# Two sequences of a turn, in lockstep or one step apart

## What was changed

In each phase a sequence's work is cut in two threads: `front` (l0x, l0f and l1x up to its queries) and `back` (the rest of l1x, and l1f) in phase 1, `l2x` and `rest` (l2f, l3x) in phase 2. Sequence 1 runs one thread behind sequence 0: while one is in its second thread the other is in its first, also across turns (sequence 0 of the next turn begins while sequence 1 of this one is in its second thread). On every engine the two threads are Python generators cut by `yield` into pieces, and `weave` merges the pieces into one instruction stream when the kernel is built, in the order of a table of times, `PACE`. Semaphores are now one per sequence instead of one per pair, and VectorE's waits on its own earlier results (`Chain`) are counted per sequence too. Operations, tiles and shapes stay as they were.

```diff
+PACE = dict(
...
+    pe=dict(
+        back=(2.03, 3.08, 5.87, 18.45, 19.3, 21.78, 22.32, 23.31, 27.91, 29.9, 30.44, 32.44, 34.37, 34.91, 36.91,
+            37.92, 39.86, 41.8, 48.38, 49.92, 52.94, 54.85, 56.76, 58.67, 60.65, 65.84, 69.57, 71.09, 84.92,
+            85.45, 86.74, 87.28, 88.27, 97.06, 99.06, 99.6, 102, 103.94, 104.48, 106.47, 107.49, 109.43, 114.39),
+        front=(0, 5.22, 8.98, 14.16, 15.21, 16.16, 17.15, 18.11, 18.99, 20.29, 21.11, 24.3, 26.55, 48.86, 51.92,
+            75.7, 80.04, 81.06, 86.44, 89.26, 91.23, 93.14, 95.15),
+        rest=(0, 10.83, 11.96, 14.03, 18.63, 22.54, 38.69),
+        l2x=(0.99, 5.88, 7.01, 8.8, 15.95, 16.52, 23.52, 24.09, 25.08, 26.68, 27.25, 28.26, 31.86, 32.43, 33.42,
+            37.13, 37.7, 38.99, 40.93, 41.5, 42.49, 43.82, 44.38, 46.7, 47.27, 48.31, 49.67, 50.74),
+    ),
...
+)
+def weave(eng, *threads):
+
+    due = [[PACE[eng][name], 0, thread] for name, thread in threads]
+    for d in due:
+        next(d[2], None)
+    while due:
+        d = min(due, key=lambda d: d[0][d[1]])
+        d[1] += 1
+        if next(d[2], "over") == "over":
+            due.remove(d)
...
+        def staggered(eng, name, first, a, second, b):
+
+            weave(name, (a, first(0, 0)))
+            with eng.Fori(0, TURNS - 1) as i:
+                j = (i + 1, -1)
+                weave(name, (b, second(i, 0)), (a, first(j, 1)))
+                weave(name, (b, second(j, 1)), (a, first((i, 1), 0)))
+            weave(name, (b, second(TURNS - 1, 0)), (a, first(TURNS - 1, 1)))
+            weave(name, (b, second(TURNS - 1, 1)))
...
-            def turn_rows(i, part, event_in, src, bk, event_out):
-
-                for p in RP:
-                    pe.wait_ge(s(event_in), at(i, 1, 0, p))
-                    for c in range(DC):
-                        ins = pe.transpose(PB[p][bk][:, c * P:(c + 1) * P], src(W[p])[:, c * P:(c + 1) * P], ident[:])
-                    ins.then_inc(s(event_out), 1)
...
+            def turn(i, p, rows, src, bk):
+                pe.wait_ge(st("rows_ready", p), rows_nth(i, rows))
+                for c in range(DC):
+                    ins = pe.transpose(PB[p][bk][:, c * P:(c + 1) * P], src[:, c * P:(c + 1) * P], ident[:])
+                ins.then_inc(st("rows_turned", p), 1)
...
+            def front(i, p):
+                yield from l0(i, p)
+                yield from gqa_in(i, p, "l1x", wq1, wk1, wv1, W[p].ct)
+
+            def back(i, p):
+                w = W[p]
+                yield from gqa_out(i, p, "l1x", wo1)
+                yield from gqa_in(i, p, "l1f", wqf, wkf, wvf, w.hT)
+                yield from gqa_out(i, p, "l1f", wof)
+                yield
+                turn(i, p, "l1f_xn", w.h0, 1)
+
+            staggered(pe, "pe", front, "front", back, "back")
...
-            with pe.Fori(0, TURNS) as i:
-                l2x(i)
-                l3x_states(i)
-                l2f(i)
-                l3x(i)
+            staggered(pe, "pe", l2x, "l2x", rest, "rest")
```

## The program it belongs to

```python
x = x + L0_xattn(layernorm(x), ctx, mask, ...)   # l0x: 16 heads of 16, clipped scores, softmax, layernorm of the result
x = x + L0_ffn(layernorm(x), ...)                # l0f: layernorm, block-quantised 256 -> 1024, gelu, quantised -> 256
x = x + L1_xattn(layernorm(x), ctx, ...)         # l1x: 16 query heads of 128, 4 key heads, rms-normed q and k
x = x + L1_ffn(layernorm(x), ...)                # l1f: causal attention with rotary q and k, then a mixture of 32 experts, top 4
x = x + L2_xattn(layernorm(x), ctx, ctx, ...)    # l2x: 32 heads of 8
x = x + L2_ffn(layernorm(x), ...)                # l2f: 256 -> 1024, relu -> 256
x = x + L3_xattn(layernorm(x), ctx, ...)         # l3x: mean of a decaying scan over ctx is added, layernorm
x = x + L3_ffn(layernorm(x), ...)                # mixture of 16 experts, top 2
```

## Where the time went without the edit

| what | value |
|---|---|
| time, median of 3 runs | 1800.98 us (1797.88 to 1803.11) |
| span of the profiled execution | 1799.9 us |
| TensorE (PE) busy | 1422.1 us, 79% |
| VectorE (DVE) busy | 1140.9 us, 63% |
| ScalarE (ACT) busy | 585.9 us, 33% |
| GpSimd (POOL) busy | 352.1 us, 20% |
| mean granted TensorE clock | 0.859 |

### Its profile

The page is one execution under the profiler, slowest core; times in us unless marked ns, Lnnn a source line. Parts: engine busy times, 40 slices in busy tenths (PEclk is TensorE's granted clock), DMA queues, the critical chain, the costliest instruction groups (busy, mean ns, idle before and its releaser), DMA issues.

```text
span 1799.9 us, 22417 instructions
## 1 busy us (share of the span) xinstructions
PE 1422.1 (79%) x7032; PEld 1097.8 (61%) x7032; DVE 1140.9 (63%) x2672; ACT 585.9 (33%) x1743; POOL 352.1 (20%) x276
## 2 busy tenths in 40 slices
PE   3567885687856878658887999999868687786998
PEld 2436564364633646426566888887656566575887
DVE  6575645746457564575637777777657474736777
ACT  1135331353312624126152233222515151421222
POOL 1020010100011100101006445451101010205541
PEclk9689895898967999679987999998878787886999
DMA  9200000000000000000008111101000000000110
GB/s 312 98 7 1 1 1 0 6 0 0 1 0 6 0 0 1 0 0 0 0 18 205 51 45 44 52 17 44 1 7 0 6 0 6 0 0 27 44 35 23
DMA packets 59363, 47.68 MB, mean 26 GB/s; under 512 B 6896, under 2 KB 56465, under 8 KB 58673
## 3 DMA queue, kind: packets, MB, share of 16 engines
q1 hardware_dynamic: 59312, 47.16, 8.8%
HBM read 46.09 MB, written 1.05 MB: 26 GB/s over the span
## 4 chain that ended last, share of the span: by engine, by line
issue 71%; PE 20%; POOL 6%; DVE 2%; POOLq 0%; ACT 0%; DVEq 0%
PE bank L503 20%; POOL pairs L436 2%; POOL pairs L434 1%; POOL pairs L414 1%; POOL pairs L408 1%; POOL parts L445 0%; DVE arena L1509 0%; DVE parts L1541 0%; DVE arena L1505 0%; DVE arena L1503 0%; DVE pairs L1531 0%; ACT parts L897 0%; DVE x_sb L1551 0%; POOLq L431 0%; DVE arena L1495 0%
## 5 line engine op out<-in xcount | busy, mean ns | idle before, releaser
L503 PE MATMUL bank<-parts 128*128 128x512 f32 (+1 forms) x2400 | 428.9, 342 | 19.2 <-DVE arena L1519 13.5
L503 PEld LDWEIGHTS bank<-parts 128*128 128x128 f32 x2400 | 376.5, 193 | 71.5 <-DVE arena L1519 14.3
L503 PE MATMUL bank<-pairs 128*128 128x8 f32 (+3 forms) x1600 | 349.9, 370 | 33.3 <-DVE pairs L408 16.7
L503 PEld LDWEIGHTS bank<-pairs 128*128 128x128 f32 x1600 | 246.4, 226 | 119.2 <-issue 98.9
L897 ACT ACTIVATE pairs<-bank 128x512 f32<-128x512 f32 (+4 forms) x264 | 132.5, 541 | 480.0 <-PE bank L503 200.5
L436 POOL TENSOR_TENSOR pairs<-pairs,neg_half 128x1 f32<-128x1 f32 x104 | 56.5, 560 | 1134.0 <-DVE pairs L1146 1134.0
L503 PE MATMUL bank<-arena,pairs 128*128 128x512 f32 (+3 forms) x640 | 236.7, 534 | 7.2 <-ACT pairs L897 5.1
L503 PEld LDWEIGHTS bank<-arena,pairs 128*128 128x128 f32 (+1 forms) x640 | 125.4, 200 | 108.2 <-issue 84.3
L1551 DVE SCALAR_TENSOR_TENSOR x_sb<-bank,arena,x_sb 128x256 f32<-128x256 f32 x400 | 165.8, 476 | 21.0 <-PE bank L503 19.6
L445 POOL TENSOR_TENSOR parts<-arena,ones 128x768 fp32r<-128x768 f32 x50 | 93.5, 1871 | 200.6 <-PE bank L503 193.6
L511 PE MATMUL bank<-ident,pairs 128*128 128x128 f32 x144 | 36.3, 367 | 116.9 <-DVE pairs L1154 111.9
(11 more groups left out here) (156 smaller groups left out, 1698.8 us busy)
## 6 DMA issues: line engine op xcount, KB each, us to landing
arena<-L_ffn_weg SPq DMA_DIRECT2D x32, 128.0 KB, 2.1
arena<-L_ffn_weu SPq DMA_DIRECT2D x32, 128.0 KB, 2.3
arena<-L_ffn_wed SPq DMA_DIRECT2D x32, 128.0 KB, 2.3
arena<-L_ffn_W SPq DMA_DIRECT2D x2, 1024.0 KB, 6.0
arena<-ctx SPq DMA_DIRECT2D x16, 128.0 KB, 2.1
arena<-L_xattn_Wq SPq DMA_DIRECT2D x1, 2048.0 KB, 13.4
arena<-L_xattn_Wo SPq DMA_DIRECT2D x1, 2048.0 KB, 17.6
arena<-L_ffn_wq SPq DMA_DIRECT2D x1, 2048.0 KB, 10.9
```

The lines of the kernel that those rows point to most:

```text
L503: ins = pe.matmul(o, l, r, start=(k == 0), stop=(k == len(pairs) - 1))
```

## Measured

The kernel now needs 2.2% more time.

The changed kernel takes 1840.72 us (median; 1834.98 to 1842.41) against 1802.05 us of the kernel before measured beside it: a ratio of 1.0217, 95% interval 1.0193 to 1.0241. It is slower by 2.2%. The profiled execution is the fastest of its four, 1834.98 us.

A forecast was written before the change was run, and what follows sets the result against it. It took the chain of one back, TensorE work plus waits its partner no longer hides, to set phase 1's step; -44 us in phase 1 and +29 in phase 2 made -15, with a steadier clock 1783 us, 1715 to 1850 in 8 of 10 cases.

The forecast's parts named there:

- 44 us less in phase 1: Phase 1: 62 + 7 x 102 + 80 = 856 us staggered, against 4 x 225 = 900 in lockstep.
- 29 more: Phase 2: steps of 46 us with ends of 40 and 32, 394 us staggered against 365 in lockstep.
- A little more for a steadier clock: Whole kernel: a small further gain beyond the sum of -15 us, given no size of its own.
- Phase 2's step: Phase 2, l2x beside the other sequence's rest: 46 us, over a floor of about 36 us.
- A step: Phase 1, one back beside the other sequence's front in a fixed order: 102 us, over a TensorE floor of 82.
- the first front alone: Start of phase 1, a front with no partner: 62 us.
- the last back alone: End of phase 1, a back with no partner: 80 us.
- The ends: Lone first and last threads: 62 and 80 us in phase 1, 40 and 32 us in phase 2.
- Slower by contention: Backs lengthened by contention: steps of 112 and 50 us, phases 926 and 422, kernel about 1884; slower in all 0.36.

## Looking back

### Why the prediction was wrong

The forecast was 1783 us, faster with a chance of 0.55: 44 us less in phase 1, 29 more in phase 2, and a little off for a steadier clock. The kernel became slower, to 1840.7 us; that time lies inside the stated range of 1715 to 1850, but on the other side of the kernel before. Phase 1 gave back 18.5 us of the 44, and phase 2 cost 52.5 in place of 29.

**The main cause.** Phase 2 grew from 377.5 to 430.0 us, more than twice what phase 1 gave back (18.5 us). Most of it is TensorE's clock. The mean granted clock of the phase fell from 0.81 to 0.75, and the same 1632 matmuls took 45.5 us longer. With idle matmuls, whose results nothing reads, put into the gaps of the staggered phase, its clock rose to 0.92, the phase fell to 384.9 us and the kernel to 1790.6 us, 0.6% faster than before the change. The same idle matmuls took only 8 us off the lockstep phase (369.3 us at 0.93). By the difference, some 37 of the 52.5 us belong to the clock that the stagger lost; this is an estimate, which takes it that the idle matmuls cost both orders alike (68.0 and 63.3 us of TensorE). The 15.6 us that remain at an equal clock are about the price of the ends (25 us in the changed kernel, at its lower clock): there a staggered step took 46.2 us and lockstep's half turn 46.1.

Which gaps let the clock fall stays open. Laid over the other sequence's norms, l2x's matmuls come in thin stretches (busy 2.3 of 4 us), and behind one of them the granted clock stood at half (0.50) and ten products took 3.42 us instead of 1.82. It stood at half as well behind the idle 4 us at the start of an l2x, and in lockstep's last two turns within a run that kept TensorE busy without a break (0.50 from 1490 to 1494 us). The idle matmuls filled the thin stretches and the starts together. The Trainium skill, "TensorE: Matmul & The Clock Gate", Part 1, section "What's actually happening", says that the throttled clock is the default and that activity releases it; the runs agree in the mean, 0.75 without and 0.92 with the added matmuls.

**"A little more for a steadier clock"** was the step that failed. In phase 1 the clock did rise, from 0.83 to 0.88, though TensorE's busy time fell by only 3 us (674.2 to 671.2). In phase 2 it fell, from 0.81 to 0.75. Lockstep kept the middle of l2x in one dense run, 34 us of it at full clock in the turn that the forecast read; the stagger spread that run out, and the forecast priced no loss there.

**Phase 2's step: 46 us forecast, 51.1 measured.** At the higher clock the forecast of a step would have held: with the idle matmuls a step is 46.2 us. The 5 us a step are 36 us of the miss. The phase of before took 377.5 us and not 365, as the forecast multiplied one turn of 91.2 us by four, while the turns' writes of `xnT` lie 92.6, 95.9 and 95.7 us apart; that gave back 12.5.

**Phase 1: 44 us less forecast, 18.5 measured.** The size was off, not the direction. A step took 106.4 us instead of 102, which is 31 us over seven steps; the first front alone took 71.8 instead of 62; the last back alone 80.2 against 80. Turns of before followed each other at 228.6 us and not 225, and the phase took 915.4 us and not 900, which gave back 15. A step is as long as the lone back plus the TensorE time that the front adds: 80.2 + 26.4 (82.4 us of TensorE in a step less 56.1 in a lone back) = 106.6. So a step leaves TensorE idle as long as a back alone, 24.0 and 24.2 us, but not in the same waits. The front's long waits for quantising, 23.6 us when it ran alone, vanished behind the back, and so did the back's 6.6 us of waiting for the normalised softmax. The back's wait for norms stayed (7.2 us alone, 8.1 a step), and others came in or grew: 4.4 us a step for the front's query expansion, 3.6 for rotary results (1.2 in a lone back). Some 8 of the 31 us lie in the two steps behind the loop's jump back, 109.4 and 109.5 us where the steps beside them took 105.5 to 105.8. Whether another order of the pieces would fill the waits was not tried.

**The ends,** the threads that run alone as the first or the last of a phase. They were in the forecast as terms (142 us in phase 1 and 72 in phase 2), and 152.0 and 72.0 were measured. They take 38 + 25 us more than the half turn that they replace, against the 55 us that the seven steps of phase 1 gain. With each phase drained and refilled once more in its middle, phase 1 grew by 38.6 and phase 2 by 19.5 us (one execution). Over four turns the gain of a step has little room to pay for them.

**Slower by contention,** the rival named at 1884 us with steps of 112 and 50 us, came near in phase 2's step (51.1), but there the clock was the larger part, as the same order took 46.2 us a step with the idle matmuls; in phase 1 (106.4) it did not come. With phase 1 staggered alone the kernel took 1786.5 us (ratio 0.9933, 0.9914 to 0.9951): that half of the change is worth keeping.

### What to carry to other kernels

Before two threads are interleaved to fill an engine's gaps, read the granted clock of the stretch, in more than one turn: a dense run at full clock that is spread over another thread's VectorE work can lose more to a halved clock than the gaps were worth. Price a pipeline of few turns with its ends, as lone first and last threads, beside the gain of a step. And look for idle time rather than for length: here a step was the lone longer thread plus the other's TensorE time, as what was filled of the longer thread's waits was made up by others.

### What the runs showed of the hardware

Added work made the kernel faster: 72 idle matmuls, 68 us of TensorE's time, took 50 us off the changed kernel, while the clock of one phase rose from 0.75 to 0.92. In lockstep, where the clock rose from 0.81 to 0.93, 63 us of them took 9 us off.

While GpSimd expands its half of the keys (128x2048, 3.61 us), an operation of VectorE on 128x256 or more that met it was held about as long. VectorE's own half took 2.29 us when it started after GpSimd's and 5.70 us beside it. In the seven other l2x of the changed kernel an operation of a norm met GpSimd's half and took 3.6 to 3.9 us, L1290 for one, whose median is 0.35. The timeline of two steps after:

```profile
1379.34 3.79 DVE L1290 TENSOR_SCALAR pairs<-x_sb,pairs 128x256 f32 x1
1379.37 3.61 POOL L535 TENSOR_TENSOR pairs<-pairs,hmask 128x2048 f32<-128x2048 f32 x1
...
1384.01 2.29 DVE L535 TENSOR_TENSOR pairs<-pairs,hmask 128x2048 f32<-128x2048 f32 x1
...
1435.48 3.61 POOL L535 TENSOR_TENSOR pairs<-pairs,hmask 128x2048 f32<-128x2048 f32 x1 [0.96 <-ACT pairs L1027]
1435.54 5.70 DVE L535 TENSOR_TENSOR pairs<-pairs,hmask 128x2048 f32<-128x2048 f32 x1
```

GpSimd's half took 3.61 us either way. TensorE waited 3.64 us for the longer expansion in the second step, and 5.45 us for the norm in the first, so starting VectorE's half later did not avoid the loss.
